# Selective-scan stage: dt*x reads x from a PSUM copy, coefficient picks on ScalarE, and the silus of z and of the gate ahead of softplus's logarithm

## The diff under test

dt*x still runs on VectorE, but reads x from a copy that ScalarE puts into the bank of `ps_y` that is free at that time (`copy_x`, three for each run); waits are added so that TensorE doesn't write that bank before it is read. The small copies of the group-norm coefficients (`coefcol`) and of the keep flag (`keepcol`) go from VectorE to ScalarE. TensorE's mixing for z starts its second bank's product as soon as the second relu has read that bank, and no longer waits for the third. ScalarE's logarithm goes behind the silus of z0, z1 and g0. The first two silus of x wait for fewer of GpSimd's products. GpSimd's first subtraction of the softplus goes from step 10 to step 12.

```diff
@@ -279,6 +279,7 @@
         h_ready = sem("h_ready")
         hst_kept = sem("hst_kept")
         coef_picked = sem("coef_picked")
+        keep_picked = sem("keep_picked")
         x_normed = sem("x_normed")
         y_out = sem("y_out")
         p_ready = sem("p_ready")
@@ -286,11 +287,12 @@
         T = range(3)
         PE = Steps(sem("pe_pre"), "xm0 xm1 xm2 c0 c1 c2 xp dt0 dt2 dt1 z0 z1 g0 z2 g1 g2")
         AC = Steps(sem("act_pre"), "hist xm0 xm1 xm2 xs0 xs1 xs2 xp ab0 re0 ab2 re2 ab1 re1 "
-                                   "ex ln zs0 zs1 gs0 zs2 gs1 gs2")
+                                   "ex zs0 zs1 gs0 ln zs2 gs1 gs2")
         PC = Steps(sem("pe_conv"), "cv0 cv1 cv2")
         AX = Steps(sem("act_conv"), "xa0 xa1 xa2")
-        DV = Steps(sem("dve_pre"), "keep m")
+        DV = Steps(sem("dve_pre"), "m")
         DX = Steps(sem("dve_dtx"), "x0 x1 x2")
+        XC = Steps(sem("act_xc"), "xc0 xc1 xc2")
         PO = Steps(sem("pool_pre"), "e0 e1 l0 d0 e2 l1 d1 l2 d2")
         PEQ = Steps(sem("pe_post"), "mo0 mo1 mo2 op0 op1")
         DVQ = Steps(sem("dve_post"), "yg0 yg1 yg2")
@@ -490,6 +492,12 @@
                             if quad == 0:
 
                                 wait(pe, y_out, rr * 3 + (tile - 1))
+                                if tile == 0:
+
+                                    wait_step(pe, DX, r, "x2")
+                                if tile == 2 and pre:
+
+                                    wait_step(pe, DX, i1, "x0")
                                 if tile == 1 and post:
 
                                     wait_step(pe, ACQ, q, "ot1")
@@ -560,8 +568,12 @@
                                     wait_step(pe, ACQ, q, "ot1")
                                 mm(bank_b, dtw[96:128, 0, :], xp[96:128, :], True, True).then_inc(PE.sem, 1)
                             if s == 10:
+                                wait_step(pe, AC, i1, "re2")
+                                mm(bank_a, wm[:, 1, 0:128], xa[:, 1, :], True, False)
                                 wait_step(pe, AC, i1, "re1")
-                                mix01((bank_b, bank_a), wm[:, 1], xa, PE).then_inc(PE.sem, 1)
+                                mm(bank_b, wm[:, 1, 0:128], xa[:, 0, :], True, False)
+                                mm(bank_b, wm[0:64, 1, 128:256], xa[0:64, 2, :], False, True).then_inc(PE.sem, 1)
+                                mm(bank_a, wm[64:128, 1, 128:256], xa[64:128, 2, :], False, True).then_inc(PE.sem, 1)
                             if s == 11:
                                 if post:
                                     wait_step(pe, ACQ, q, "ot1")
@@ -612,6 +624,10 @@
                                                    scale=a_neg[:, 2 * sv + j:2 * sv + j + 1])
                     ins.then_inc(da_ready, 1)
 
+                def copy_x(pv, tile, bank):
+
+                    nc.scalar.activation(ps_y[:, bank, :], xs[:, pv, tile, :], ACT.Copy).then_inc(XC.sem, 1)
+
                 def silu(out, in_, bias=0.0):
                     return nc.scalar.activation(out, in_, ACT.Silu, bias=bias)
 
@@ -619,6 +635,14 @@
                     i1, q, nx = r + 1, r - 1, 1 - par
                     for s in range(UN):
                         U = r * UN + s
+                        if conv and s == 0:
+                            wait(act, x_normed, r + 2)
+                            nc.scalar.activation(coefcol[:, :, :, :].rearrange("c b p j -> c (b p j)"), coef_v[:, t, k, :],
+                                                 ACT.Copy).then_inc(coef_picked, 1)
+                        if pre and s == 0:
+
+                            at = keep_v[:, i1 // 2, i1 % 2, :] if isinstance(i1, int) else keep_v[:, t - 1 + k, 1 - k, :]
+                            nc.scalar.activation(keepcol[:, nx, :], at, ACT.Copy).then_inc(keep_picked, 1)
                         if S and by_pool(s):
                             decay(r, s)
                         if S and s + 1 < UN and not by_pool(s + 1):
@@ -631,6 +655,10 @@
                                 keep_states(s - 3, par)
                             elif not (isinstance(r, int) and r == 0):
                                 keep_states(UN + s - 3, 1 - par)
+                        if S and s == 1:
+
+                            wait_step(act, DX, r, "x1")
+                            copy_x(par, 2, par)
                         if pre:
                             if s == 0:
                                 wait_step(act, PC, i1, "cv2")
@@ -638,9 +666,18 @@
                                 wait_step(act, PE, i1 - 1, "z2")
                                 silu(xa[:, 1, :], bank_a).then_inc(AX.sem, 1)
                                 silu(xa[:, 2, :], bank_b).then_inc(AX.sem, 1)
+                            if s == 16:
+
+                                wait_step(act, AC, i1, "gs2")
+                                copy_x(nx, 0, par)
+                            if s == 22:
+                                if S:
+
+                                    act.wait_ge(y_out, r * 3 + 2)
+                                copy_x(nx, 1, nx)
                             if s in (1, 2):
                                 if s == 1:
-                                    wait_step(act, DV, i1, "keep")
+                                    act.wait_ge(keep_picked, r + 2)
                                     wait_step(act, PO, i1 - 1, "e2")
                                     wait_step(act, PE, i1 - 1, "c2")
                                     nc.scalar.mul(xh[:, :, 0:2], xh[:, :, TC:TC + 2], keepcol[:, nx, :])\
@@ -651,10 +688,10 @@
                                     nc.scalar.activation(xh[:, n, 2:TC + 2], (bank_a, bank_b, bank_a)[n], ACT.Copy)\
                                       .then_inc(AC.sem, 1)
                             if s == 5:
-                                if post:
-
-                                    act.wait_ge(yz_ready, r * 3)
                                 for n in T:
+                                    if post:
+
+                                        act.wait_ge(yz_ready, r * 3 + (n - 2))
                                     wait_step(act, PE, i1, f"c{n}")
                                     silu(xs[:, nx, n, :], (bank_b, bank_a, ps_y[:, nx, :])[n], cols[:, n, 3:4])\
                                         .then_inc(AC.sem, 1)
@@ -689,11 +726,6 @@
                             if s == 9:
                                 wait_step(act, AC, i1, "ab1")
                                 nc.scalar.activation(ab[:, :, :], ab[:, :, :], ACT.Exp, scale=-1.0).then_inc(AC.sem, 1)
-                            if s == 11:
-
-                                wait_step(act, PO, i1 - 1, "d2")
-                                wait_step(act, AC, i1, "ex")
-                                nc.scalar.activation(lg[:, :, :], ab[:, :, :], ACT.Ln, bias=1.0).then_inc(AC.sem, 1)
                             for name in ZG_AT.get(s, ()):
                                 tile = int(name[1])
                                 if name == "z0":
@@ -725,7 +757,14 @@
                                     silu(xa[:, n, :], (bank_b, bank_a)[n]).then_inc(AX.sem, 1)
                         if (pre and (s in (0, 5) or s in ZG_AT)) or (conv and s in XA_AT):
                             nc.scalar.preload_act_table_set("natural_log_exp_and_others")
-
+                        if pre and s == 11:
+
+                            wait_step(act, PO, i1 - 1, "d2")
+                            wait_step(act, AC, i1, "ex")
+                            nc.scalar.activation(lg[:, :, :], ab[:, :, :], ACT.Ln, bias=1.0).then_inc(AC.sem, 1)
+
+                coef_v = coef[:, :, :, :, :, :].rearrange("c g (t k) b p j -> c (g t) k (b p j)", k=2)
+                keep_v = keep[:, :].rearrange("p (t k o) -> p t k o", k=2, o=1)
                 all_runs(act, body)
 
             @block.vector
@@ -734,14 +773,6 @@
                     i1, q, nx = r + 1, r - 1, 1 - par
                     for s in range(UN):
                         U = r * UN + s
-                        if conv and s == 0:
-                            wait(dve, x_normed, r + 2)
-                            nc.vector.tensor_copy(coefcol[:, :, :, :].rearrange("c b p j -> c (b p j)"), coef_v[:, t, k, :])\
-                              .then_inc(coef_picked, 1)
-                        if pre and s == 0:
-
-                            at = keep_v[:, i1 // 2, i1 % 2, :] if isinstance(i1, int) else keep_v[:, t - 1 + k, 1 - k, :]
-                            nc.vector.tensor_copy(keepcol[:, nx, :], at).then_inc(DV.sem, 1)
                         if S:
                             tile = s // 8
                             if s == 0:
@@ -786,15 +817,14 @@
                                 wait_step(dve, AC, i1, "ex")
                                 nc.vector.tensor_scalar(xh[:, :, 0:TC], ab[:, :, :], 1.0, 1.0, ALU.add, ALU.subtract)\
                                   .then_inc(DV.sem, 1)
```

(9 more changed lines are left out.)

## The program it belongs to

```python
dt = softplus(einsum('blr,dr->bld', dt_r, dt_w) + dt_b)
A = -exp(A_log)
def step(h, inp):
    dt_t, x_t, B_t, C_t = inp
    da = exp(dt_t[..., None] * A)
    h = da * h + (dt_t * x_t)[..., None] * B_t[:, None, :]
    return h, einsum('bdn,bn->bd', h, C_t)
y = scan(step, h0, (dt, xm, Bm, Cm)) + xm * Dp
y = y * silu(z)
ym = einsum('bld,ed->ble', y, out_w)
out = einsum('bhwd,cd->bhwc', ym * silu(x_gate), out_proj_w)
```

## Where the time went without the edit

| | |
|---|---|
| time, median of 3 | 8868.44 us (8842.34 to 8871.01) |
| profiled execution | 8956.86 us, span 8955.2 us |
| TensorE matmul busy | 7957.6 us, 89% |
| VectorE busy | 7635.9 us, 85% |
| GpSimd busy | 6429.9 us, 72% |
| ScalarE busy | 5655.0 us, 63% |
| ScalarE, one copy of 128x512 out of PSUM (L651) | 596 ns |
| TensorE's granted clock, 3000 to 4000 us | 0.92 of full |

### Profiler output for the unedited kernel

One profiled execution on the slowest core, in us unless ns is written; L12 is line 12 of the kernel. 1 busy time (PEld: TensorE's weight loads), 2 busy tenths in 40 slices (PEclk: granted clock), 3 DMA queues, 4 the chain that ended last, 5 costly groups with the idle time before them and its releaser, 6 DMA issues. The chain is left out here.

```text
span 8955.2 us, 124037 instructions
## 1 busy us (share of the span) xinstructions
PE 7957.6 (89%) x31268; PEld 2783.8 (31%) x31268; DVE 7635.9 (85%) x9322; ACT 5655.0 (63%) x9816; POOL 6429.9 (72%) x3744
## 2 busy tenths in 40 slices
PE   2989999999999999999999999999869979978888
PEld 1222222222222222222222222222225545544444
DVE  4899999999999999999999999999967657768778
ACT  1667667666666666666666676666636635546666
POOL 0888888888888888888888888888865523333333
PEclk9999999999999999999999999999869989999999
DMA  5777777777777777777777777777758765555543
GB/s 144 191 196 205 200 192 203 200 190 196 194 197 194 190 196 202 193 186 193 197 194 189 192 201 193 190 192 195 198 138 197 177 184 153 141 142 117 132 112 92
DMA packets 869585, 1609.71 MB, mean 180 GB/s; under 512 B 81873, under 2 KB 247761, under 8 KB 858514
## 3 DMA queue, kind: packets, MB, share of 16 engines
q1 hardware_dynamic: 862738, 1530.18, 67.8%
q10 hardware_dynamic: 4608, 50.33, 1.3%
q0 software_dynamic: 1792, 25.17, 0.7%
HBM read 1345.31 MB, written 260.05 MB: 179 GB/s over the span
## 5 line engine op out<-in xcount | busy, mean ns | idle before, releaser
L803 POOL TENSOR_TENSOR p<-h,c_t 128x1024 f32<-128x1024 f32 x1536 | 3617.5, 2359 | 684.1 <-DVE h L767 683.2
L767 DVE TENSOR_TENSOR_SCAN h<-da,hst,ps_x 128x512 f32<-128x512 f32 x2304 | 2810.9, 1261 | 0.0
L759 DVE TENSOR_TENSOR ps_x<-ps_x,b_t 128x512 f32<-128x512 f32 x2304 | 1478.5, 687 | 413.9 <-PE ps_x L416 413.8
L416 PE MATMUL ps_pp<-xin,taps 96*128 96x512 f32 (+1 forms) x4608 | 1694.1, 607 | 32.0 <-ACT xin L716 32.0
L611 ACT ACTIVATE da<-dtb,a_neg 128x512 f32<-128x512 f32 x2304 | 1526.1, 711 | 110.0 <-DVE h L767 73.8
L416 PE MATMUL ps_x<-dtx,xsel 32*128 32x512 f32 x4608 | 1348.3, 672 | 262.8 <-DVE h L767 262.8
L803 POOL TENSOR_TENSOR dxb<-dxb,b_t 128x512 f32<-128x512 f32 x768 | 1034.8, 1347 | 122.8 <-DMA dxb<-dx_rows 122.5
L611 ACT ACTIVATE ps_x<-dtb,a_neg 128x512 f32<-128x512 f32 x768 | 498.1, 683 | 726.1 <-DVE h L767 726.1
L767 DVE TENSOR_TENSOR_SCAN h<-ps_x,hst,dxb 128x512 f32<-128x512 f32 x768 | 937.6, 1261 | 19.4 <-ACT ps_x L611 16.3
L416 PEld LDWEIGHTS ps_pp<-xin,taps 96*128 96x128 f32 (+1 forms) x4608 | 564.4, 162 | 1129.0 <-issue 1051.3
L416 PE MATMUL ps_y<-p,ysel 128*32 128x512 f32 x6144 | 884.9, 650 | 6.6 <-POOL p L803 6.6
(11 more groups left out here) (160 smaller groups left out, 12365.7 us busy)
## 6 DMA issues: line engine op xcount, KB each, us to landing
dtb<-dt_rows SPq DMA_DIRECT2D x3072, 256.0 KB, 5.1
dxb<-dx_rows SPq DMA_DIRECT2D x768, 256.0 KB, 4.7
dt_rows<-dt SPq DMA_DIRECT2D x192, 256.0 KB, 3.1
dx_rows<-dtx SPq DMA_DIRECT2D x192, 256.0 KB, 5.1
b_xt<-in_x SPq DMA_DIRECT2D x32, 1536.0 KB, 13.3
b_dl<-delta_chunks SPq DMA_DIRECT2D x32, 1536.0 KB, 18.4
spectrum<-b_fa SPq DMA_DIRECT2D x128, 384.0 KB, 6.1
b_at<-spectrum SPq DMA_DIRECT2D x64, 768.0 KB, 8.8
```

The lines of the kernel that those rows point to most:

```text
L416: return nc.tensor.matmul(out, lhsT, rhs, start=start, stop=stop)
L759: nc.vector.tensor_tensor(bu[:, j, :], bu[:, j, :], b_t[:, par, b, :], ALU.mult)\
L767: ins = nc.vector.tensor_tensor_scan(h[:, s % NH, j, :], decay[:, j, :], bu[:, j, :], hst[:, 2 * s + j:2 * s + j + 1], ALU.mult, ALU.add)
L803: return nc.gpsimd.tensor_tensor(out, a, b, op)
```

## Expected

TensorE and VectorE were taken to bound the scan stage in turns. Gains of 129 us idleness, 70 us lowered clock and 32 us earlier z product sum to 231 us, from 8868 to about 8640 us, range 8470 to 8790 us.

## On the chip

Change in run time: -4.2%.

The kernel after takes 8488.07 us (median; 8478.68 to 8505.71) against 8869.73 us before: ratio 0.9577, 95% interval 0.9550 to 0.9603, 382 us less. The prediction was 8640 us, with 8470 to 8790 us as the range. The trace before is of an execution of 8956.86 us, 87 us above its median, and the one after of 8478.68 us, so a difference between the two traces is somewhat larger than the one between the kernels.

A forecast was written before the change was run, and what follows sets the result against it.

The forecast's parts named there:

- The bound: Scan stage: TensorE and VectorE take turns as the bound; VectorE time removed counts only where it holds TensorE up.
- the second half of a run is TensorE's: Middle to end of a run: TensorE has no idle time at full clock (14.00 of 14.00 us), VectorE little slack (12.69).
- VectorE term: Faster dt*x takes 299 us off VectorE; counted on the path: 129 us of TensorE idleness and 70 us of lowered clock.
- 32 pairs of runs: The 5.25 us dt*x comes once in two runs, costing 4.03 us idleness and an estimated 2.2 us of clock a pair.
- The order: Ahead of z's matmuls, mid-run: the earlier product shortens a 1.57 us wait; 0.5 us a run counted, 32 us.
- The way to a slower time: Run start: VectorE waits for ScalarE's tile 2 copy, TensorE idles and loses its clock; 8900 us, chance of slower 0.07.

## Review

### Why the time fell by 4.3%, and why the prediction's range held without the whole cause

**Main cause.** In the kernel before, VectorE's dt*x of tile 1 took 5.2 or 5.3 us in 51 of 64 runs instead of 0.66 us, near a run's end: it ended only when GpSimd had run out of work, each time 0.55 us behind GpSimd's last instruction. TensorE fell idle for about 4 us and went on at half its clock. The wait belongs to no one instruction. Two kinds of VectorE's instructions meet it: dt*x with two SBUF operands, and, a step later, the 96x12 copy of the normalisation coefficients. The first one reached takes the wait, and the other comes after it for free. So the gain needs both to go:

| kernel | time, us | ratio to before |
|---|---|---|
| before, dt*x from PSUM alone | 8942.36 | 1.0060 (1.0038 to 1.0083) |
| before, dt*x of tile 1 alone from PSUM | 8967.72 | 1.0094 (1.0070 to 1.0118) |
| before, dt*x from PSUM and picks (the small copies of coefficients and keep flag) on ScalarE | 8568.28 | 0.9678 (0.9639 to 0.9717) |
| before, changed order alone | 8821.22 | 0.9929 (0.9905 to 0.9954) |
| after, with dt*x from two SBUF operands | 8824.18 | 0.9925 (0.9893 to 0.9956) |
| after, with the picks on VectorE | 8870.43 | 1.0010 (0.9991 to 1.0030) |
| after | 8488.07 | 0.9577 (0.9550 to 0.9603) |

With dt*x from PSUM and both picks on ScalarE the kernel took 287 us less than before; the changed order of ScalarE's and TensorE's work makes up the rest, 80 us between the two medians, 90 us by the ratios. TensorE's wait for the scan, over the whole execution, is 262.8 us before, 311.5 us with dt*x from PSUM alone, 102.1 us with the picks on ScalarE as well, and 99.2 us after. The rows were measured in three series, each beside the kernel before, so rows are compared by their ratios.

The Trainium skill, "SBUF — State Buffer", section "Who interferes with whom", says that VectorE contends with GpSimd when both its inputs are in SBUF, and that a `copy` can contend too, by a mode that takes both of VectorE's port pairs. The traces agree for both kinds: dt*x takes 0.66 us or up to 5.3 us with two SBUF inputs and 661 ns in the mean with one in PSUM; the copy takes 140 ns or 6.4 us. That it is this mode which makes the copy contend, and that the 128x1 copy of the keep flag is free of it, was not tested by itself.

**The bound, and that the second half of a run is TensorE's.** The prediction said that VectorE's time is worth something only where it holds up TensorE. Right: tile 0's dt*x took 1.53 us where TensorE was never idle, and the stretch ahead of it is as full after the change:

```profile
3077.00:3081.00 4.00, 4.00 (x11) 1.36 (x11) 4.00 (x5) 3.20 (x6) 4.00 (x3) 1.00 0.28 66
```

Counting VectorE's busy time would mislead in two ways. The profile books the wait for GpSimd as busy, so that dt*x from PSUM took 304 us off its own line (431.1 us, against 192 x 661 ns = 127 us) and yet VectorE's busy time in all rose from 7635.9 to 7679.4 us, in the copy. And with the changed order alone VectorE was busy 7780.9 us, 145 us more than before, and the kernel was 56 us faster.

**The size of the VectorE term.** The prediction priced the long dt*x at "32 pairs of runs": 129 us of idleness and an estimated 70 us of lowered clock, 199 us. The runs showed 287 us for this part. The step that failed is the count: it was read from two neighbouring runs, of which one had a dt*x of 5.25 us and the other one of 1.70 us. Over all 64 runs of the kernel before, 51 have the long one. At the predicted 6.2 us each that is 316 us, near the 287 us measured; the price was about right, the count too low by more than a third. Its two parts can be estimated: TensorE's wait for the scan fell by 161 us (262.8 to 102.1 us; the waits of about 4 us went, shorter ones of about 1 us came), which leaves some 126 us of the 287 us for the lowered clock and the rest, 2.5 us for each of the 51, where the prediction had estimated 2.2 us.

**The step that was missing.** The prediction took the whole of this gain for dt*x's; it doesn't mention the two picks (the small copies on VectorE), which take 0.14 us each in the trace before, though they stand right behind the wait and profit from it. With dt*x from PSUM alone the coefficient copy rose from a median of 140 ns to 6320 ns, and the time to 8942 us. The total came out within the range, 18 us above its lower end, because the change happens to move both: that is luck. The forecast gain of 231 us is three fifths of the 382 us measured.

**The order** (the logarithm behind three silus, the product for z started earlier, looser waits of the silus of x, GpSimd's first subtraction two steps later). Predicted as 32 us; alone it brought 56 us, and on top of the other two parts 80 us. The mechanism was the one named, a shorter wait ahead of the z product and the clock behind it, and its size was too low. The wait is about 1.57 us in 62 of 64 runs with the old order and 0.42 us with the new one; the same eight matmuls took 5.79 us at half clock and 3.34 us at full clock in the runs shown. With dt*x from PSUM and the picks on ScalarE in the old order they began at half clock in 40 of 64 runs, in the kernel after in none. Between these two kernels' traces TensorE's busy time fell by 61 us (7773.1 to 7712.1 us, for the same number of matmuls) and its idle time by 25 us, so most of this part is clock. TensorE's waits for ScalarE on `dt`, `xs` and `zs` fell together by 59 us (123.7 + 84.9 + 27.5 to 49.0 + 0.8 + 127.2 us). Those for x's silus, 84.9 us, went and had not been counted; the new ones for z's silus, up to 1.4 us each, give part of it back, and some of the rest returned as other waits. With dt*x still on two SBUF operands the order alone brought less because it met the wait for GpSimd more often, 93 dt*x over 4 us in place of 51.

**The way to a slower time.** The prediction feared that VectorE would stand still for ScalarE's copy at a run's start, and put 8900 us on it. It did not happen: in 2000 us of the kernel after, VectorE waits for TensorE 122.9 us and for ScalarE's decays 22.5 us, and for no copy of x; in the whole execution it waits for one once, 6.9 us.

```profile
DVE ps_x L790 <- PE ps_x L418: 122.9, 129, 4.8
DVE h L798 <- ACT ps_x L623: 22.5, 34, 0.8
```

What stays open: why VectorE is let in behind GpSimd's current instruction in some cases (77 dt*x of 1.5 to 1.7 us in the kernel before) and only when GpSimd has run out of work in others (51); that GpSimd's work is the cause rests on the ends of the waits and on moving VectorE's operands, since no run took work off GpSimd. Open too is whether a coefficient copy in another form on VectorE would do as well.

### What to carry to other kernels

When an instruction's time swings between its bare length and several microseconds, look at what the other engine does until the moment it ends; if the two share a resource, list every instruction that needs it, the tiny ones too, since the wait moves to the next of them once the first is cured. Parts of a change can be worth less than nothing alone and 3% together, so undo each part from the full version as well as adding each to the old one. Count how often a pattern comes over the whole stage before multiplying its price. When you compare a wait before and after, find the same step in both timelines: a wait of the same kind nearby can belong to another place.

### What the runs showed of the hardware

- A VectorE copy of 96x12 numbers takes 140 ns (median in the kernel before) or up to 6.39 us (with dt*x from PSUM alone), the latter when it meets GpSimd at work.
- VectorE can be kept out over several back-to-back instructions of GpSimd, until GpSimd has no more: the copy that began at 3034.61 us stood while GpSimd started four more, one behind the other, until 3040.95 us, and 61 of the 64 copies of that kernel ended 0.03 us behind GpSimd's last instruction. It isn't always so: in the kernel before, 77 dt*x of 1.5 to 1.7 us got in behind GpSimd's current instruction, and GpSimd's next one was longer for it (1.73 us in place of 1.26 us).
- The profile counts such a wait as VectorE's busy time: 20 copies of 96x12 numbers have 117.2 us (with dt*x from PSUM alone), against 0.14 us for one that doesn't wait.
- TensorE's four matmuls behind an idle time of 4.03 or 4.80 us took 2.07 or 2.08 us, at half clock; behind one of 1.22 us they took 1.13 us, at a granted clock of 0.97 (the kernel after).
- Behind a wait of 1.57 us TensorE's eight matmuls for z began at half clock in 31 of 64 runs of the kernel before and took 5.79 us in the one shown; behind 0.42 us they began at full clock each time and took 3.34 us (the kernel after).
